# Spectral filter of a fused kernel: blocks 2 to 24 as three products of rounded parts

## The diff under test

For blocks 2 to 24 the filter and the tokens are each split into a rounded part (type float32r) and the rounded rest. POOL splits the filter in six pieces as soon as ScalarE has written `hker`, and VectorE splits the tokens after the copy to `u4`. Each of the 23 blocks is then high x high, high x low and low x high, in place of one full-float product; blocks 0, 1 and 25 to 63 stay. `u4` now has the sequence innermost, so that the columns of a block are contiguous, and ScalarE's copy of the result puts them back in the old order. The split parts lie in buffers that are free at that time.

```diff
+ROUNDED = range(2, 25)
...
-        u4, c4 = sb("u4", P, B, N // 4), sb("c4", P, B, N // 4)
+        u4 = sb("u4", P, N // 4, B)
+        c4 = mixers[:, 0:B * (N // 4)].rearrange("p (b n) -> p b n", b=B)
...
+        hker_high = [zs[:, 512 * n:512 * n + 512] for n in range(4)] + [g3[:, 512:1024], g3[:, 1024:1024 + 3 * P]]
+        hker_low = [kept[:, 0:512], kept[:, 512:1024], kept_too[:, 0:512], kept_too[:, 512:1024], g3[:, 1536:2048], kept_too[:, 1024:1024 + 3 * P]]
+        u_high, u_low = (sb22(name, P, B * N // 4)[:, :] for name in ("u_high", "u_low"))
...
             pool.wait_ge(sem("hker_ready"), C // 2)
             nc.gpsimd.memset(negm[:, :, :, :], 0.0).then_inc(sem("zeroed"), 1)
+            for n, (high, low) in enumerate(zip(hker_high, hker_low)):
+                width = high.shape[1]
+                exact = hker[:, 8 + 16 * n:8 + 16 * n + width // C, :].rearrange("p l e -> p (l e)")
+                link(nc.gpsimd.tensor_copy(high, exact))
+                tt(low, exact, high, ALU.subtract).then_inc(sem("hker_split"), 1)
...
-            nc.scalar.copy(c4[:, :, :].rearrange("p b n -> p (b n)"), ps[:, 2, :]).then_inc(sem("stu_ready"), 1)
+            nc.scalar.copy(c4[:, :, :], ps[:, 2, :].rearrange("p (n b) -> p b n", b=B)).then_inc(sem("stu_ready"), 1)
...
-                ins = mm(ps[:, 2, :].rearrange("p (b n) -> p b n", b=B)[:, :, m:nb],
-                         hker[:, 4 * m:4 * m + 4, :].rearrange("p l e -> p (l e)"), u4[:, :, 0:nb - m],
+                if m in ROUNDED:
+                    n, at = (m - ROUNDED[0]) // 4, (m - ROUNDED[0]) % 4 * P
+                    if at == 0:
+                        pe.wait_ge(sem("hker_split"), n + 1)
+                    if m == ROUNDED[0]:
+                        pe.wait_ge(sem("u_split"), 2)
+                    high, low = (t[n][:, at:at + P] for t in (hker_high, hker_low))
+                    for k, source in ((high, u_high), (high, u_low), (low, u_high)):
+                        mm(ps[:, 2, B * m:B * nb], k, source[:, 0:B * (nb - m)], start=False, stop=False)
+                    continue
+                ins = mm(ps[:, 2, B * m:B * nb],
+                         hker[:, 4 * m:4 * m + 4, :].rearrange("p l e -> p (l e)"), u4[:, 0:nb - m, :].rearrange("p n b -> p (n b)"),
                          start=(m == 0), stop=(m == nb - 1))
...
-            V.tensor_copy(u4[:, :, :].rearrange("p b (t k) -> p k (b t)", k=4),
-                               ps[:, 1, :].rearrange("p (k n) -> p k n", k=4)).then_inc(sem("stu_zT_ready"), 1)
+            V.tensor_copy(u4[:, :, :].rearrange("p (t k) b -> p k b t", k=4),
+                               ps[:, 1, :].rearrange("p (k b t) -> p k b t", k=4, b=B)).then_inc(sem("stu_zT_ready"), 1)
+            dve.wait_ge(sem("stu_zT_ready"), 1)
+            V.tensor_copy(u_high, u4[:, :, :].rearrange("p n b -> p (n b)")).then_inc(sem("u_split"), 1)
+            dve.wait_ge(sem("u_split"), 1)
+            V.tensor_tensor(u_low, u4[:, :, :].rearrange("p n b -> p (n b)"), u_high, ALU.subtract).then_inc(sem("u_split"), 1)
```

More of the change, by code:

```diff
@@ L310, in build @@
         zp = sb("zp", P, 2 * B, C)
-        sb("kept", P, 10240 - (4872 + 2 * N + 12 * N + 2 * B * C))
+        kept = sb22("kept", P, 10240 - (4872 + 2 * N + 12 * N + 2 * B * C))
         zs = sb22("zs", P, B * N)
@@ L322, in build @@
         uv3 = sb("uv3", P, 4, C)
-        sb("kept_too", P, 2 * HEADS3 * P // 2 - 5 * P)
+        kept_too = sb22("kept_too", P, 2 * HEADS3 * P // 2 - 5 * P)
         x0, x1, x2, x3, x4, x5 = (sb(f"x{n}", P, PIX) for n in range(6))
```

## What the kernel has to compute

```python
def _compute_spectral(u, sigma, phi, Mpp, Mpm):
    U_plus, U_minus = _stu_conv(phi, u, PADDED_SL)   # causal convolution over the tokens, by FFT
    s = sigma ** SIGMA_POW
    out = jnp.einsum('btkd,k,kde->bte', U_plus, s, Mpp)
    out = out + jnp.einsum('btkd,k,kde->bte', U_minus, s, Mpm)
    return out

def _compute_ar_u(Mu, u):
    out = jnp.zeros(u.shape[:2] + (Mu.shape[-1],), dtype=u.dtype)
    for i in range(Mu.shape[0]):
        ui = jnp.pad(u, ((0, 0), (i, 0), (0, 0)))[:, :sl]
        out = out + jnp.einsum('btd,de->bte', ui, Mu[i])
    return out

out = _compute_spectral(u, sigma, phi, Mpp, Mpm) + _compute_ar_u(Mu, u)
```

## Baseline

| | |
|---|---|
| median of 3 runs | 387.5 us (386.91 to 387.88) |
| profiled execution | 387.65 us, span 385.9 us, mean granted clock 0.965 |
| TensorE products, busy | 350.5 us (91%), 3005 |
| VectorE, busy | 257.4 us (67%) |
| ScalarE, busy | 177.1 us (46%) |
| GpSimd (POOL), busy | 85.8 us (22%) |
| spectral filter, L1169 | 128 passes, 164.6 to 194.5 us |
| granted clock from 164.5 to 195 us | 1.00 |
| last POOL work ahead of the filter | 0.53 us at 136.98 us |

### Profiler output for the unedited kernel

One profiled execution on the slowest core, in us unless ns is written; L12 is line 12 of the kernel. 1 busy time (PEld: TensorE's weight loads), 2 busy tenths in 40 slices (PEclk: granted clock), 3 DMA queues, 4 the chain that ended last, 5 costly groups with the idle time before them and its releaser, 6 DMA issues.

```text
span 385.9 us, 7425 instructions
## 1 busy us (share of the span) xinstructions
PE 350.5 (91%) x3005; PEld 203.4 (53%) x3005; DVE 257.4 (67%) x509; ACT 177.1 (46%) x368; POOL 85.8 (22%) x166
## 2 busy tenths in 40 slices
PE   4689689999998999899999999999999999998890
PEld 2464345464464556446957465555555555553480
DVE  4785759997143482800052778989899898964867
ACT  2575339413464241000024076776767767665221
POOL 4874088007020010000000001112111121124306
PEclk9957999999999999999989999999999999999986
DMA  7900000000222000000000000000000000000000
GB/s 246 392 1 3 0 1 2 0 0 2 37 94 101 16 2 4 0 0 2 0 0 2 2 3 2 2 2 3 2 2 2 3 3 2 2 3 0 0 2 27
DMA packets 5045, 9.26 MB, mean 24 GB/s; under 512 B 2322, under 2 KB 2962, under 8 KB 4626
## 3 DMA queue, kind: packets, MB, share of 16 engines
q1 hardware_dynamic: 5012, 8.79, 6.4%
HBM read 8.51 MB, written 0.54 MB: 23 GB/s over the span
## 4 chain that ended last, share of the span: by engine, by line
PE 68%; DVE 14%; DMA 4%; POOL 4%; ACT 3%; SPq 3%; issue 2%; POOLq 0%; DVEq 0%; ACTq 0%
PE ps L1196 18%; PE ps L1217 9%; PE ps L1169 8%; PE ps L1004 5%; PE ps L875 5%; DMA x<-mix_shifted 4%; PE ps L1208 3%; SPq L455 3%; PE ps L1202 2%; PE ps L1190 2%; POOL arena L623 2%; PE ps L1054 1%; DVE wT L1428 1%; PE ps L1228 1%; ACT arena L744 1%
## 5 line engine op out<-in xcount | busy, mean ns | idle before, releaser
L1658 DVE TENSOR_REDUCE negm<-ps 128x2 f32<-128x512 f32 x128 | 85.7, 676 | 18.5 <-PE ps L1196 17.3
L800 ACT ACTIVATE probT<-ps 128x512 f32<-128x512 f32 x128 | 69.5, 594 | 39.8 <-PE ps L1202 39.8
L1202 PE MATMUL ps<-zmax,wq 32*128 32x256 f32 x512 | 75.7, 400 | 0.0
L1196 PE MATMUL ps<-wq,zr 32*128 32x256 f32 x512 | 75.4, 400 | 0.0
L1196 PEld LDWEIGHTS ps<-wq,zr 32*128 32x128 f32 x512 | 47.4, 184 | 27.6 <-DVE negm L1658 14.9
L875 PE MATMUL ps<-inv,pack_c 128*128 128x512 f32 (+2 forms) x112 | 50.3, 571 | 0.9 <-DVE stat L1397 0.9
L607 POOL TENSOR_TENSOR o<-raw,recipT 128x256 f32<-128x256 f32 x32 | 23.5, 735 | 122.2 <-DVE recipT L1680 101.7
L1202 PEld LDWEIGHTS ps<-zmax,wq 32*128 32x128 f32 x512 | 47.9, 184 | 2.2 <-issue 1.2
L1217 PE MATMUL ps<-probT,zp 128*32 128x256 f32 x512 | 40.5, 389 | 0.8 <-ACT raw L806 0.8
L875 PEld LDWEIGHTS ps<-inv,pack_c 128*128 128x128 f32 x112 | 19.7, 195 | 19.9 <-issue 17.8
L1169 PE MATMUL ps<-u,arena 128*128 128x512 f32 (+42 forms) x128 | 29.9, 395 | 0.3 <-DVE u L1636 0.3
(11 more groups left out here) (330 smaller groups left out, 586.5 us busy)
## 6 DMA issues: line engine op xcount, KB each, us to landing
pack_p<-in_p SPq DMA_DIRECT2D x1, 1372.5 KB, 10.8
fwd<-in_fwd SPq DMA_DIRECT2D x1, 1024.0 KB, 8.7
inv<-in_inv SPq DMA_DIRECT2D x1, 1024.0 KB, 13.2
fwd<-mix_shifted SPq DMA_DIRECT2D x4, 256.0 KB
x<-mix_shifted SPq DMA_DIRECT2D x4, 256.0 KB
kq_fwd<-in_kq_fwd SPq DMA_DIRECT2D x1, 768.0 KB, 6.5
mphi<-in_mphi SPq DMA_DIRECT2D x1, 512.0 KB, 11.4
pack_c<-in_c SPq DMA_DIRECT2D x1, 351.5 KB, 4.7
```

The costliest lines, as they stand in the source:

```text
L800: nc.scalar.activation(probT3[:, h % 8, :], ps[:, 3 + h % 3, :], ACT.Exp, scale=float(C) ** -0.5).then_inc(sem("exp3"), 1)
L1196: return mm(ps[:, h % 3, t * N:(t + 1) * N], zr[r, q // 4 * N + t * P:q // 4 * N + (t + 1) * P], wq[r, q % 8, :], start=True, stop=True, t ...
L1202: return mm(ps[:, 3 + h % 3, c * N:(c + 1) * N], wq[r, q % 8, c * P:(c + 1) * P], zmax3[r, q % 2, :], start=True, stop=True, tile_position ...
L1658: V.tensor_reduce(negm[:, h // 4 % 2, :, 32 * (h % 4)], ps[:, h % 3, :].rearrange("p (t n) -> p t n", t=2), AX_X, ALU.max, negate=True).th ...
```

## Expected

TensorE's spectral filter was taken as the bound: 15.9 us (or 15.6) removed, 11.7 us added, net -3.9 to -4.2 us; with small allowances for the strided copy and friction, 383.9 us, 3.6 us less, range 383.0 to 385.4 us.

## Measured

Faster: a run takes 0.59% less time than it did.

The changed kernel takes 385.01 us (median of 5 runs, 384.76 to 385.60), beside 387.40 us for the kernel before (5 runs, 386.91 to 387.88). The ratio is 0.9941, with a 95% interval from 0.9926 to 0.9955. It is faster by 2.4 us, where 3.6 us was forecast. Timed a second time, beside the experiments, it took 385.65 us (6 runs) against 387.35 us, a ratio of 0.9959 (0.9945 to 0.9974). The two timings put the gain at 1.7 to 2.4 us.

The account below looks back on a forecast made before the run.

Parts of the forecast that it names:

- a little slowing: While POOL splits the filter, VectorE may be slowed a little; TensorE's clock-keeping work covers most of that stretch.
- the price of a rounded product: In the filter's blocks 2 to 24: 0.42 ns a column, so 69 added one-pass products of 28,152 columns take 11.7 us.
- The term taken away: Full-float passes of filter blocks 2 to 24 on TensorE: 9,384 columns at 1.69 ns, 15.9 us removed.
- The loads: Weight loads of the rounded products on TensorE: hidden, with products 0.21 us apart at 512 columns.
- The split of the tokens: VectorE's cast and subtraction after the copy ending at 164.52: done by about 166.0, while TensorE has work until 166.2.
- The split of the filter: POOL's twelve operations, with no other POOL work from 137.5 us: end near 153 us at the latest, 13 us early.
- The strided read of PSUM: ScalarE's copy of the result, now reading PSUM at a stride: 0 to 0.5 us allowed on the path.
- The strongest way to slower: Half clock in the filter: rounded products take 23.5 us, kernel near 395 us; slower by over 0.3% had chance 0.03.

## Looking back

### Why the prediction was right in direction and too high in size

The forecast was 383.9 us, 3.6 us less, in a range of 383.0 to 385.4. The first timing, 385.01 us, lies inside, and a second one, 385.65 us, lies just outside. The gain is 1.7 to 2.4 us, about half to two thirds of the forecast.

**The main cause of the gain: blocks 2 to 24 of the spectral filter take 12.8 us of TensorE in place of 15.8 us.** The filter bounds the kernel while it runs, so this reached the end. With the column order and buffers of the change but all products in full float, the kernel took 387.09 us beside 386.69 us before (ratio 1.0005, 0.9992 to 1.0019): they give no time that shows. Beside a kernel that has POOL's split but only full-float products (388.46 us), the changed one took 385.65 us, 2.8 us less; in the traces the filter became 2.96 us shorter, 27.05 us in place of 30.01.

**The first of two causes of the shortfall, 1.1 to 1.3 us by the timings: POOL's split of the filter slows VectorE ahead of the filter.** The prediction expected a little slowing, covered by TensorE's clock-keeping work; that step failed. With POOL's split alone added, and no product changed, the kernel took 1.1 us more than the same kernel without it (388.22 us, 387.09 us), and the stretch before the filter, in a profile with the full clock all through it, grew from 27.5 to 29.3 us. With the split moved beside the filter, the kernel took 384.39 us against 385.65 us. VectorE's operations were held by POOL's (1.09 us in place of 0.17, 1.64 in place of 0.69), its token copies came 4.5 us late, and TensorE's clock-keeping products, meant to cover them, left 3.4 us of room: before, the products that read them started 9.43 us after the clearing of `negm` and the copies ended after 5.99. TensorE started them 1.12 us later, 10.55 us after that clearing, and with further held operations of VectorE the next copy, of the Gram matrix, came 1.9 us late, of which 1.75 us were left at the start of the filter. The timings put the cost lower, at 1.1 to 1.3 us. A part of the reason may be the granted clock: where it fell to its half level in this stretch, the stretch took 29.20 us without POOL's work in it and 29.26 us with it, so there POOL's work cost next to nothing. How many executions have such a fall is not shown.

The Trainium skill, page "SBUF — State Buffer", section "Who interferes with whom", states this as a rule: VectorE's second port pair is GpSimd's only one, an operation of VectorE with two SBUF inputs or in a two-port mode contends with a GpSimd operation that reads SBUF, whoever starts first holds the pair for its whole instruction, and a reduction never contends. The trace agrees in the main: the square, with two inputs, and the scalings of 16 and of 512 columns ended 0.55, 0.03 and 0.29 us behind the POOL subtraction that was under way when they started, and the reduction stayed at 0.69 us beside POOL's work. In which mode the scalings ran no run here shows.

**The second cause, of like size, 1.1 us: the price of a rounded product was mis-sized.** The prediction had seven earlier rounded products of 512 columns 0.21 us apart, from 1.46 us for their seven weight loads, and 11.7 us for the 69 new ones. The 69 took 12.8 us. 1.46 us by seven is 0.209 us, less than the 0.213 us of 512 columns at one column per cycle of 2.4 GHz, and the 11.7 us are that bare minimum for 28,152 columns. The 1.46 us reach from the start of the first load to the end of the seventh, so they hold six steps and one load of 0.19 us, and the steps are not equal: the first two loads stood 0.11 us apart, the others 0.23 us. Single loads of that line in the timeline before show it:

```profile
60.49 0.19 PEld L985 LDWEIGHTS ps<-wT 128*128 128x128 f32 x1
60.73 0.19 PEld L985 LDWEIGHTS ps<-wT 128*128 128x128 f32 x1
60.96 0.19 PEld L985 LDWEIGHTS ps<-wT 128*128 128x128 f32 x1
61.20 0.19 PEld L985 LDWEIGHTS ps<-wT 128*128 128x128 f32 x1
```

So a rounded product of 512 columns takes about 0.23 us, 19 ns over the 0.213 us of its columns. Of the 69 new ones each took 16 ns over its columns on average, which is the missing 1.1 us (69 x 16 ns). A full-float pass is only about 3 ns over its columns, so the side taken away had no such surcharge.

**The sum.** The filter gained 2.96 us, and the stretch ahead of it lost 1.1 to 1.3 us by the timings. That leaves 1.7 to 1.9 us, as the second timing has it (1.7 us); the first one (2.4 us) lies above.

**What held.** The term taken away was 15.8 us, forecast as 15.9. The loads hid behind the products. The split of the tokens was done 0.26 us before block 2 needed it. The split of the filter was complete at 148.6 us, against a bound of 153. The strided read of PSUM cost nothing (585 ns, before 587), where up to 0.5 us had been allowed. The strongest way to slower, the granted clock at its half level under single-pass products, did not come: the clock was 1.00 through all of them.

**What flattered the first look.** The traces alone seem to show 2.6 us, of which 1.49 lie before the filter is even prepared. There the granted clock left the half level of the opening at 32.8 us after the start instead of 34.5. The changed kernel, profiled again, left it at 35.2 us and had the same landmark at 136.62 us. So the landmark moves between executions of one kernel, by 1.13 us here, and the new buffers and column order do not bring it, as the 387.09 us above show. The other rows sum to -1.1 us, while the timings say -2.4 and -1.7 us with intervals that reach down to -1.7 and -1.0. How much of that gap is scatter is open.

### What to carry to other kernels

Replacing one full-float product (two passes, each at half speed) by three rounded ones saves a quarter of the columns' time at best, less about 16 ns for each rounded product: 19% here (12.8 for 15.8 us) for widths of 320 to 496, and by the same figures, as an estimate, less for narrower ones. Before giving "free" work to POOL, look at what VectorE does in that stretch. If it runs a chain of operations of the kinds held here (with two SBUF inputs, or scalings) that something waits for, put POOL's work where VectorE waits, here beside the filter, even if the order of the products has to change for it. And take the rate of a stream from single instructions in the middle of it, not from a group's total divided by its count.

### What the runs showed of the hardware that was not expected

- A VectorE operation of 16 columns took 1.09 us in place of 0.17 because a subtraction of POOL was under way; POOL's own cast took 1.07 us in place of 0.61 behind an operation of VectorE. The delay follows the other engine's instruction, not the size of one's own.
- Rounded single-pass products with a new weight load each ran 16 to 19 ns over their columns' time at the full clock, full-float passes about 3 ns. No run here shows why.
- The granted clock fell to its half level for 3.4 us behind the small products near 138 us in two of the eight profiles, though the same products run there in all eight, and in one other profile near 118 us. Where it met the 16 clock-keeping products they took 8.83 us in place of 7.13. One profile can so hide a gain (the stretch took 29.20 us where another execution of the same kernel had 27.52, and the kernel is 1.26 us faster over six runs), and one can seem to show a loss that has another cause (29.26 us with POOL's split alone, at the half clock).
